# Two-layer graph network: one of every 80 row gathers fetched row by row by two other queues

### What is the reference?

```python
# layer 0
x_t = mlp2(h); e_t = mlp2(edge_attr)
msgs = x_t[src] * e_t * dp_scale
agg = segment_sum(msgs, dst)
x = x + layernorm(h + agg * res_w) * gamma + beta
# layer 1, with h = relu(layernorm(x))
feat = concat([h[dst], h[src] - h[dst]])
m = relu(feat @ W1 + b1) @ W2 + b2
x = x + segment_max(m, dst)
```

### What was edited?

The tile loops hold ten tiles in one turn (39 turns and one tile more). In the tenth tile of each turn the last of the eight gathers is left out on POOL: its 128 rows are fetched one by one, each by a plain DMA of 256 bytes whose address comes from a register, 84 of them by SP and 44 by ACT, spread over the tiles of the turn. The registers are loaded from `row_idx`, a table of those row numbers in SBUF. The rows go to `side_sb`, and so does the gather before it (the other stream's). The zero fill goes from SP to ACT, and the two flag rows of a tile come by one transfer and not by two. Both layers are changed in this way.

```diff
+GT = 10
+SP_SPLIT = (0, 9, 19, 28, 37, 47, 56, 65, 75, 84)
+ACT_SPLIT = (84, 90, 95, 100, 106, 112, 117, 122, 128)
...
+            def fetch_rows(table, landed, g, part):
+                lo, hi = SP_SPLIT[part], SP_SPLIT[part + 1]
+                at = bass.at_runtime_partition(row_idx[0:1, lo:hi], g)
+                _, rows = nc.values_load_multi_w_load_instructions(
+                    at, engines=[mybir.EngineType.SP], min_val=0, max_val=N - 1,
...
+                for n, row in enumerate(rows):
+                    p = lo + n
+                    sp.dma_start(side_sb[p:p + 1, D:2 * D], table[bass.ds(row, 1), :]).then_inc(landed[p // 32], 16)
+
+            def sp_tiles(load, store, rows):
...
+                with sp.Fori(1, GR - 1) as i:
+                    for q in range(GT):
+                        t, u = i * GT + q, i * (GT // 2) + q // 2
+                        load(t + 2, u + 1, q % 2)
+                        store(t, u, q % 2)
+                        if q < GT - 2:
+                            rows(i, q + 1)
+                        if q == GT - 1:
+                            rows(i + 1, 0)
...
-                for s in range(2):
-                    sp.dma_start(seg_sb[k][s:s + 1, :], same_row[bass.ds(t * SC + s * SEAM, SC)].rearrange("(a n) -> a n", a=1)).then_inc(seg_in[k], 16)
+                sp.dma_start(seg_sb[k][0:2, :], both_streams(t)).then_inc(seg_in[k], 16)
...
             def store(t, u, k):
-                sp.dma_start(tile_rows(first_rows, t), zeros[:, :]).then_inc(zeroed, 16)
                 sp.wait_ge(rows_ready, t + 1)
...
                 for j in range(J):
                     for s in range(2):
+                        to = got_sb[k][:, (2 * j + s) * D:(2 * j + s + 1) * D]
+                        if q == GT - 1 and j == J - 1:
+                            if s == 1:
+                                continue
+                            to = side_sb[:, 0:D]
                         pool.indirect_dma_start(
-                            got_sb[k][:, (2 * j + s) * D:(2 * j + s + 1) * D], None, table,
+                            to, None, table,
...
             def layer0(t, u, k, g, q, last=False):
                 if since(t, 1):
                     rows_copy(t - 1, u + k - 1, 1 - k, back_done, stored, rows_ready)
                 if not last:
                     edge_mlp(t + 1)
+                zero_fill(t)
+                fetch_rows(node_table, side_in, xT_done, t, g, q)
+
+            def fetch_rows(table, landed, used, t, g, q):
+                if q >= GT - 2 or (isinstance(t, int) and t >= GR * GT):
+                    return
+                if since(t, GT):
+                    act.wait_ge(used, g * GT)
+                lo, hi = ACT_SPLIT[q], ACT_SPLIT[q + 1]
+                at = bass.at_runtime_partition(row_idx[0:1, lo:hi], g)
+                _, row_regs = nc.values_load_multi_w_load_instructions(
+                    at, engines=[mybir.EngineType.Activation], min_val=0, max_val=N - 1,
...
+                for n, row in enumerate(row_regs):
+                    p = lo + n
+                    act.dma_start(side_sb[p:p + 1, D:2 * D], table[bass.ds(row, 1), :]).then_inc(landed[p // 32], 16)
...
+            def wait_rows(landed, side, k, g, q):
+                pe.wait_ge(landed[k], got_count(g, q))
+                if q == GT - 1:
+                    for part in side:
+                        pe.wait_ge(part, g * (32 * 16) + 32 * 16)
```

More of the change, by code:

```diff
@@ L29, in stream_sizes, with build @@
     return tiles, tiles * SC
-def build(nc, x, src_streams, dst, attr_streams, W1n, b1n, W2n, b2n, W1e, b1e, W2e, b2e,
+def build(nc, x, src_streams, src_rows, dst, attr_streams, W1n, b1n, W2n, b2n, W1e, b1e, W2e, b2e,
           res_w, dp_scale, gamma, beta, W1, b1, W2, b2, out):
@@ L47, in build @@
     H_LAST = HC - HT * (ST - 1)
+    GR = ST // GT
+    assert GT % 2 == 0 and GR * GT < ST and GR * P == src_rows.shape[0] * src_rows.shape[1] and len(SP_SPLIT) == GT
     assert NC * NP == N and 2 * HC <= NC * D and NC % CH == 0 and CH == 5 * GB and HC * P == E
@@ L136, in build @@
         scales = sb("scales", [NP, 2])
+        side_sb = sb("side_sb", [P, 2 * D])
+        row_idx = sb("row_idx", [GR, P], I32)
         idx_sb = [sb(f"idx_sb{i}", [P, HT], I32) for i in range(2)]
@@ L166, in build @@
         attr_in, seg_in, got_in, stored = sems("attr_in"), sems("seg_in"), sems("got_in"), sems("stored")
-        zeroed = sem("zeroed")
+        zeroed, row_idx_in = sem("zeroed"), sem("row_idx_in")
+        side_in, side1_in = sems("side_in", 4), sems("side1_in", 4)
         hid_lin = sem("hid_lin")
@@ L201, in supertiles, with groups, got_count @@
             body(ST - 1, ST // 2, 0, True)
+        def groups(eng, body, first=0):
+            for q in range(first, GT):
+                body(q, q // 2, q % 2, 0, q)
+            with eng.Fori(1, GR) as i:
+                for q in range(GT):
+                    body(i * GT + q, i * (GT // 2) + q // 2, q % 2, i, q)
+            for q in range(ST - GR * GT):
+                body(GR * GT + q, GR * (GT // 2) + q // 2, q % 2, GR, q, GR * GT + q == ST - 1)
+        def got_count(g, q):
+            fewer = 1 if q % 2 else 0
+            per_group = GT // 2 * HT - fewer
+            return g * (per_group * 16) + ((q // 2 + 1) * HT - (1 if q == GT - 1 else 0)) * 16
         def blocks(t, c0, n=CH):
@@ L245, in _ @@
             sp.dma_start(idx_all[:, 0:ST * HT], src_streams).then_inc(idx_in, 16)
+            sp.dma_start(row_idx[:, :], src_rows).then_inc(row_idx_in, 16)
             def const(dst_ap, src_ap):
@@ L277, in _, with both_streams @@
             sp.wait_ge(same_stored, 16)
-            sp.wait_ge(pool_const, 1)
+            def both_streams(t):
+                ap = same_row[bass.ds(t * SC, SC)]
+                return bass.AP(ap.tensor, ap.offset, [[SEAM, 2], [1, SC]])
+            def fetch_rows(table, landed, g, part):
[3 more added lines that the diff above has]
+                    at, engines=[mybir.EngineType.SP], min_val=0, max_val=N - 1,
+                    skip_runtime_bounds_check_because="the source of an edge is a row of the node table")
+                for n, row in enumerate(rows):
+                    p = lo + n
+                    sp.dma_start(side_sb[p:p + 1, D:2 * D], table[bass.ds(row, 1), :]).then_inc(landed[p // 32], 16)
+            def sp_tiles(load, store, rows):
+                load(0, 0, 0)
+                load(1, 0, 1)
+                rows(0, 0)
+                for q in range(GT):
+                    load(q + 2, q // 2 + 1, q % 2)
+                    store(q, q // 2, q % 2)
+                    if q < GT - 2:
+                        rows(0, q + 1)
+                    if q == GT - 1:
+                        rows(1, 0)
+                with sp.Fori(1, GR - 1) as i:
+                    for q in range(GT):
+                        t, u = i * GT + q, i * (GT // 2) + q // 2
+                        load(t + 2, u + 1, q % 2)
+                        store(t, u, q % 2)
+                        if q < GT - 2:
+                            rows(i, q + 1)
+                        if q == GT - 1:
+                            rows(i + 1, 0)
+                for t in range((GR - 1) * GT, ST):
+                    if t + 2 < ST:
+                        load(t + 2, t // 2 + 1, t % 2)
+                    store(t, t // 2, t % 2)
+                    if t % GT < GT - 2 and t < GR * GT:
+                        rows(GR - 1, t % GT + 1)
             def load(t, u, k):
@@ L296, in store @@
                 sp.dma_start(tile_rows(scan_rows, t), rows_sb[k][:, :]).then_inc(stored[k], 16)
[L298 to L308, removed]
+            sp.wait_ge(row_idx_in, 16)
+            sp.wait_ge(table_stored, 32 * NCH)
+            sp_tiles(load, store, lambda g, part: fetch_rows(node_table, side_in, g, part))
             sp.wait_ge(stored[0], 16 * (ST // 2 + 1))
@@ L324, in load1 @@
                     sp.nop(nofuse=True)
-                for s in range(2):
-                    sp.dma_start(seg_sb[k][s:s + 1, :], same_row[bass.ds(t * SC + s * SEAM, SC)].rearrange("(a n) -> a n", a=1)).then_inc(seg1_in[k], 16)
+                sp.dma_start(seg_sb[k][0:2, :], both_streams(t)).then_inc(seg1_in[k], 16)
                 if since(t, 2):
@@ L335, in store1 @@
                 sp.dma_start(tile_rows(scan_rows1, t), rows_sb[k][:, :]).then_inc(stored1[k], 16)
[L337 to L347, removed]
+            sp.wait_ge(table1_stored, 32 * NCH)
+            sp_tiles(load1, store1, lambda g, part: fetch_rows(node_table1, side1_in, g, part))
             sp.wait_ge(stored1[0], 16 * (ST // 2 + 1))
@@ L381, in _, with gather @@
             pool.wait_ge(table_stored, 32 * NCH)
-            def gather(table, ready, used, landed, t, k):
+            def gather(table, ready, used, landed, t, k, q):
                 pool.wait_ge(ready, t + 1)
@@ L389, in gather @@
                     for s in range(2):
```

(65 more changed lines are left out.)

### What does the profiler show before the change?

One profiled execution on the slowest core, in us unless ns is written; L12 is line 12 of the kernel. 1 busy time (PEld: TensorE's weight loads), 2 busy tenths in 40 slices (PEclk: granted clock), 3 DMA queues, 4 the chain that ended last, 5 costly groups with the idle time before them and its releaser, 6 DMA issues.

```text
span 8400.8 us, 80139 instructions
## 1 busy us (share of the span) xinstructions
PE 5341.3 (64%) x15268; PEld 2661.3 (32%) x15268; DVE 3573.5 (43%) x4599; ACT 1780.7 (21%) x2876; POOL 6224.8 (74%) x6572
## 2 busy tenths in 40 slices
PE   6777777777777777777435555555555555555551
PEld 4333333333333333333212222222222222222220
DVE  5555555555555555555623333333333333333333
ACT  2111111111111111111112222222222222222220
POOL 2777777777777777777777777777777777777776
PEclk9655555555555555555555555555555555555555
DMA  2333333333333333333112222222222222222221
GB/s 79 92 92 92 92 92 92 92 92 92 92 92 92 92 92 92 92 92 92 52 54 79 79 79 79 79 79 79 79 79 79 79 79 79 79 79 79 79 79 51
DMA packets 475777, 695.67 MB, mean 83 GB/s; under 512 B 141072, under 2 KB 142764, under 8 KB 475504
## 3 DMA queue, kind: packets, MB, share of 16 engines
q1 hardware_dynamic: 265390, 480.09, 16.8%
q0 software_dynamic: 209792, 215.25, 12.3%
q10 hardware_dynamic: 578, 0.13, 0.0%
HBM read 373.74 MB, written 321.17 MB: 83 GB/s over the span
## 4 chain that ended last, share of the span: by engine, by line
POOL 60%; issue 26%; DMA 5%; PE 5%; DVE 3%; POOLq 1%; ACT 0%; SPq 0%; DVEq 0%; ACTq 0%
POOL got_sb L390 58%; DMA got_sb<-node_table,idx_sb 5%; PE psum L613 3%; POOL agg_sb L418 1%; POOL first_rows L411 1%; PE psum L593 0%; POOLq L198 0%; DVE idx_sb L856 0%; PE psum L582 0%; PE psum L609 0%; POOL agg_sb L403 0%; DVE psum L792 0%; DVE h_sb L789 0%; DVE psum L785 0%; DVE h_sb L796 0%
## 5 line engine op out<-in xcount | busy, mean ns | idle before, releaser
L390 POOL DMA_INDIRECT got_sb<-node_table,idx_sb x6256 | 5916.1, 946 | 2041.4 <-issue 1853.7
L613 PE MATMUL psum<-ident,got_sb 128*128 128x128 f32 x3128 | 871.1, 434 | 2037.6 <-DMA got_sb<-node_table,idx_sb 2037.6
L613 PEld LDWEIGHTS psum<-ident,got_sb 128*128 128x128 f32 x3128 | 560.3, 217 | 2714.7 <-issue 1378.0
L638 PE MATMUL psum<-hid_sb,W2e_sb 128*128 128x512 f32 x782 | 810.6, 1140 | 603.6 <-DVE hid_sb L799 603.6
L996 DVE TENSOR_TENSOR_SCAN first_sb<-psum,first_sb,eT_sb 128x512 f32<-128x512 f32 x390 | 500.2, 1283 | 1040.1 <-ACT eT_sb L541 1040.1
L613 PE MATMUL psum<-ident,run_sb 128*128 128x128 f32 x3128 | 829.6, 421 | 2.1 <-DVE run_sb L1015 2.1
L1003 DVE TENSOR_TENSOR hid_sb<-first_sb,psum 128x512 f32<-128x512 f32 x391 | 268.8, 688 | 1314.8 <-PE psum L613 1314.8
L634 PE MATMUL psum<-attr_sb,W1e_sb 64*128 64x512 f32 x782 | 808.9, 1136 | 4.9 <-DMA attr_sb<-in_attr_streams 4.9
L736 PE MATMUL psum<-act_sb,W_sb 128*128 128x512 f32 x782 | 748.7, 1061 | 0.1
L484 ACT ACTIVATE rows_sb<-psum 128x512 f32<-128x512 f32 x782 | 459.9, 588 | 1274.3 <-PE psum L613 1274.3
L547 ACT ACTIVATE act_sb<-hid_sb 128x512 f32<-128x512 f32 x391 | 246.0, 629 | 2141.8 <-DVE hid_sb L1003 2141.8
(11 more groups left out here) (141 smaller groups left out, 3834.6 us busy)
## 6 DMA issues: line engine op xcount, KB each, us to landing
scan_rows<-rows_sb SPq DMA_DIRECT2D x782, 256.0 KB, 2.1
got_sb<-node_table,idx_sb POOLq DMA_INDIRECT x6256, 2.4
first_rows<-zeros SPq DMA_DIRECT2D x391, 256.0 KB, 2.1
first_sb<-first_rows SPq DMA_DIRECT2D x391, 256.0 KB, 2.6
attr_sb<-in_attr_streams SPq DMA_DIRECT2D x391, 128.0 KB, 2.6
seg_sb<-same_row SPq DMA_DIRECT2D x1564, 1.0 KB
node_table<-agg_sb SPq DMA_DIRECT2D x10, 560.0 KB
agg_sb<-scan_rows,last_idx POOLq DMA_INDIRECT x200, 2.4
```

The source lines that it names most:

```text
L390: pool.indirect_dma_start(got_sb[k][:, (2 * j + s) * D:(2 * j + s + 1) * D], None, table, bass.IndirectOffsetOnAxis(ap=idx_sb[k][:, s * J ...
L613: last = pe.transpose(bank[b][:, j * P:(j + 1) * P], rows(j), ident[:, :])
L638: pe.matmul(bank[1][:, :], W2e_sb[:, :], hid_sb[:, :], start=True, stop=True).then_inc(e_mm, 1)
```

### What were the times without the change?

| what | value |
| --- | --- |
| time, median of three | 8385.85 us (8384.97 to 8386.38) |
| profiled execution, its own time | 8402.75 us |
| span of its trace | 8400.8 us |
| POOL busy | 6224.8 us (74%) |
| PE busy | 5341.3 us (64%) |
| DVE busy | 3573.5 us (43%) |
| ACT busy | 1780.7 us (21%) |
| chain that ended last: POOL, issue, DMA | 60%, 26%, 5% |
| all 6256 gathers (L390): busy, idle before them | 5916.1 us, 2041.4 us |

### What was expected?

The prediction took POOL's issue of gathers as the bound in both tile loops: 8386 - 97 us for 78 fewer gathers = 8289, plus 3 us for longer loops = 8292 us, with a range of 8268 to 8345 us.

### Faster or slower?

The kernel now needs 2.2% more time.

| | before | after |
| --- | --- | --- |
| median, us | 8386.11 | 8571.12 |
| lowest and highest, us | 8384.97 to 8386.53 | 8563.16 to 8577.28 |
| span of the profiled execution, us | 8400.8 | 8565.9 |

The ratio is 1.022 with a 95% interval of 1.0208 to 1.0232: the change makes the kernel 185 us slower.

A forecast was written before the change was run, and what follows sets the result against it.

The forecast's parts named there:

- One gather costs 1.249 us of POOL, and 78 fewer save 97 us: POOL, both tile loops: one gather fewer in each of 39 turns per layer, 78 x 1.249 = 97 us off the end.
- A row costs SP 0.375 us: SP's queue: each small computed-address transfer takes 0.375 us, so 84 in ten tiles add 3.2 us per tile.
- The register loads, which no row priced, fit into 4 us of idle time: SP: beyond roughly 2.8 us of growth per tile, some 4 us of idle time are left for unpriced register loads.
- SP and ACT have idle time to spare, so the loads and stores start later and POOL doesn't wait for them: Tile loops: SP idles 6.9 us per layer 0 tile, ACT 5.5 in layer 1; added work fits without POOL waiting.
- The forecast's own way to the slower side: SP at about 0.9 us a row exceeds its free time by 0.7 us in 782 tiles: 8936 us; slower's chance 0.11.
- Longer loop bodies cost about 3 us: Tile loops: longer bodies and their turns add 3 us, raising the sum from 8289 to 8292 us.

### Why was the prediction wrong?

The measured outcome is 185 us slower where 94 us faster was forecast. The main cause is a ring of dependencies in layer 0: work on SP, PE, DVE and ACT that hands on from one to the next, and that with the added rows can't keep up with POOL. SP put its nine or ten row fetches, and one register load ahead of them, between the store of one tile and the attribute load of a later one; ACT put its five or six ahead of the copy that SP's store waits for. PE then waited 663.4 us for the attributes in layer 0, DVE copied the indices late, and POOL, which before the change had no index wait between gathers in either layer, stood still 171 us. With SP's loads put ahead of its rows, and no row left out, the kernel took 8362.8 us, 208 us less than with the change as it was made and 25 us less than the kernel before, and POOL's index waits were gone.

**One gather costs 1.249 us of POOL, and 78 fewer save 97 us.** Right as a price: without any row fetches, and with the 80th gather on POOL again, the restructured kernel took 8387.5 us, as before. With that gather left out and half the descriptor buffer it took 8308.6 us, 78.4 us less than before; 16.7 us of pauses and 8 us of longer gathers stayed there, and 97 - 16.7 - 8 = 72 is within the interval of what was measured.

**A row costs SP 0.375 us.** Nearly right: ten took 3.99 us and nine 3.6, 0.40 us a row.

**The register loads, which no row priced, fit into 4 us of idle time.** As a sum they did fit, but the term was left without a size, and it wasn't small: one load of ten numbers took SP 2.74 us in the chain of waits, and the gap ahead of the rows was 1.68 us for a third of the blocks and 3.0 to 3.1 for the others (medians of layer 0). With one number loaded per block, and its row fetched for the whole block, the kernel took 8379.6 us. The Trainium skill, "DMA: Bandwidth & Descriptors", section "Latency and other measured facts", puts the floor of such a load at about 600 ns. The trace with one number per load went below that: the 702 loads of SP took 0.54 us in the median and 0.43 us at the least, so here the measured numbers decide.

**SP and ACT have idle time to spare, so the loads and stores start later and POOL doesn't wait for them.** This step failed. The idle time is really there. SP still waited for ACT's rows in layer 0 after the change, 1016.9 us in all, so its work didn't fill it:

```profile
SPq L360 <- ACT rows_sb L535: 1016.9, 330, 7.3
```

But the forecast compared sums of work with sums of idle time and didn't ask what stands behind the added work in the same queue. The attribute load moved from 1.06 to 7.67 us after the store's start, and in the chain of waits two tiles of the ring took 21.07 us where POOL's pace asks for 19.98. Nor did it ask how far PE was ahead of POOL: before the change PE waited only 0.87 us per tile for gathers in layer 0, and 4.3 us in layer 1. In layer 1 the same rows on the same queues cost POOL no index wait at all, which fits this larger room; no run tried it by itself. The forecast's own way to the slower side, SP as the slowest engine at 0.9 us a row, isn't what happened either: ten rows with their load took about 7.0 us, 0.70 us a row, and SP was left with idle time.

**Longer loop bodies cost about 3 us.** As to the loops this was right: the kernel before with only POOL's loop at ten tiles took 8399.3 us against 8399.6 on the same chip. But 79 gathers in a turn, with this descriptor buffer, make POOL pause 24 times in each layer, 0.6 to 4 us each over the normal gap: 58.6 us in the kernel without row work, 60% of the gain. The pauses vanish with 80 in a turn and fall to 16.7 us with half the buffer. Why a smaller buffer helps, and what POOL does in the pause, the runs don't show.

**Nothing was forecast for the length of a gather.** After the change 120 gathers of layer 0 took over 1.0 and up to 1.46 us. 119 of them start 0.04 to 0.51 us after DVE's in-place `hid_sb` instruction, and end 0.81 to 0.83 us after that instruction ends:

```profile
2062.29 0.94 POOL L441 DMA_INDIRECT got_sb<-node_table,idx_sb  x1 [0.30 <-issue]
2063.42 0.69 DVE L885 SCALAR_TENSOR_TENSOR hid_sb<-hid_sb 128x512 f32<-128x512 f32 x1 [1.24 <-ACT hid_sb L541]
2063.54 1.39 POOL L441 DMA_INDIRECT got_sb<-node_table,idx_sb  x1 [0.30 <-issue]
```

2063.54 + 1.39 is 0.82 after 2063.42 + 0.69. A gather that began before the instruction, or more than 0.57 us after its start, kept its 0.94 or 0.95 us. The Trainium skill, "SBUF — State Buffer", section "Who interferes with whom", says that a DVE instruction with two SBUF inputs contends with a GpSimd instruction that reads SBUF; this one names the same SBUF tile as both inputs, and the trace agrees: its end is what the 119 gathers follow by 0.82 us. Before the change a gather was running at the start of that instruction in each of the 391 tiles of layer 0; it had begun 0.06 to 0.74 us earlier, and none was lengthened. With turns of 79 and delays on PE the two no longer keep step, and the longer gathers cost 39.2 us. That this drift is the reason is read from the traces and wasn't tried by itself.

### What carries over to other kernels?

Idle time of a queue says how much work it can take, not where. Before work is put on SP or ACT, follow what stands behind it in that queue around the ring back to itself, and compare the whole ring with the pace of the bounding engine; put loads that others wait for ahead of filler work. When the number of indirect DMAs in a loop turn is changed, look for new gaps on POOL, and try another descriptor buffer or another number. Here 80 in a turn had no gaps, and with 79 half the buffer was worth 42 us.

### What did the runs show of the hardware?

- One load of ten values from SBUF into SP's registers took 2.74 us. The gap ahead of the rows was 0.87 us with one value, 1.68 us with nine values from column 0, 28 or 56 of the table, 3.07 us with nine from column 19, 47 or 75, and 3.01 us with ten from column 9, 37 or 65 (medians of layer 0). Where the block starts went with more of the time than whether it has nine or ten values.
- A plain DMA of 256 bytes with its address in a register took SP 0.40 us (ten in 3.99), and 0.32 us where one register served all (nine in 2.85).
- Without row work POOL paused 24 times in 3089 gathers with 79 in a turn and a buffer of 32768 bytes, 17 times and shorter with 16384 bytes, and never with 16, 32 or 80 in a turn at 32768.
- 119 gathers that started 0.04 to 0.51 us after the start of DVE's in-place f32 instruction of 128x512 ended 0.81 to 0.83 us after the end of it, in place of lasting 0.94 us.
